# Score maxima, gates and shared units moved between slots, and the mask's load and cast moved in the head

## What was changed

- The score maxima of an image are no longer taken all three at one round of VectorE's ranking: each has its own round, three steps ahead of its exponential. The exponentials go from 8 to 11 steps behind the last score stage. The round for image 3, which lay six rounds early, loses that exception.
- The values' stage (`v`) goes behind the three score stages, and the fixed gap ahead of `t0` is dropped.
- The gates of a tile are made up to a slot (block) earlier, the first ones in block 1 of the tile before, and their transposed rows are loaded a slot earlier. Gates leave the tile's own first block.
- The two shared units of a tile go from its first block to its last (steps 1 and 3), so that a block holds at most 6 units and, with gates, at most 7; their input is loaded correspondingly. Two units of the 16-token tile go four steps earlier.
- In the head, the mask's load is issued ahead of the values' weights, its cast to bf16 comes behind the queries' copy, and 7 identity matmuls more are run (2 ahead of the first transpose, 5 ahead of the position matmul).

```diff
--- before.py
+++ after.py
@@ -70,16 +70,16 @@
 DOWN_LAG = 4
 PREPARE, INVERT = 8, 13
 EXP_AT = {3: 0, 5: 1, 7: 2, 11: 3}
-REST_SPOTS = {(1, 0, 5): (0, "quarter", 0), (1, 0, 8): (1, None, 0), (1, 0, 11): (2, None, 1), (1, 2, 11): (3, "quarter", 1),
-              (1, 3, 11): (4, "quarter", 2), (2, 0, 13): (5, "quarter", 3)}
+REST_SPOTS = {(1, 0, 5): (0, "quarter", 0), (1, 0, 8): (1, None, 0), (1, 0, 11): (2, None, 1), (1, 2, 7): (3, "quarter", 1),
+              (1, 3, 7): (4, "quarter", 2), (2, 0, 13): (5, "quarter", 3)}
 RIDES = [(1, 0), (1, 1), (1, 2), (1, 3)]
 REST_SLOT = 12, 3
 REST_DOWNS = {OCT * block_no(t, g) + o + DOWN_LAG for t, g, o in REST_SPOTS}
 assert len(REST_SPOTS) == REST_UNITS
 
 
-STAGES = ["embed", "turn_x", "q", "k", "v", "s0", "s1", "s2", "t0", "t1", "t2", "mix", "turn_o", "proj", "turn_h"]
-GAP = {"turn_x": 4, "t0": 9, "turn_o": 4, "turn_h": 4}
+STAGES = ["embed", "turn_x", "q", "k", "s0", "s1", "s2", "v", "t0", "t1", "t2", "mix", "turn_o", "proj", "turn_h"]
+GAP = {"turn_x": 4, "turn_o": 4, "turn_h": 4}
 PERIOD = 58
 AHEAD = 3
 FREE = {None: [0, 2, 4, 6, 8, 10, 12, 14], 0: [1, 5, 7, 9, 11, 13, 15], 1: [1, 5, 7, 13],
@@ -96,7 +96,7 @@
 
 def exp_steps(s2):
 
-    return [step for step in range(s2 + 8, s2 + 16) if step % OCT != PREPARE][0:3]
+    return [step for step in range(s2 + 11, s2 + 19) if step % OCT != PREPARE][0:3]
 
 
 def attention_steps():
@@ -105,7 +105,7 @@
     for i in range(AHEAD - 1, IMAGES):
         step = max(at.get((i - 1, "turn_o"), -1) + 1, PERIOD * (i - AHEAD))
         if i < AHEAD:
-            step = 3 - GAP[REST_OF[0]] + 1
+            step = 2
         for stage in REST_OF if i < AHEAD else STAGES:
             if stage != "embed":
                 step += GAP.get(stage, 2)
@@ -140,9 +140,10 @@
 
     spots = {(0, 0, 0): (1, 1), (0, 0, 1): (1, 2), (1, 0, 9): (2, None)}
     for i in range(AHEAD, IMAGES):
-        rounds = 2 * ROUNDS * (ATT_PE[i, "s2"] + 5 - 8) // OCT + 2 * (2 * ROUNDS)
-        block, r = divmod(rounds - (ROUNDS // 2 if i == AHEAD else 0), 2 * ROUNDS)
-        spots[block, r // ROUNDS, r % ROUNDS] = i, None
+        for c, step in enumerate(exp_steps(ATT_PE[i, "s2"])):
+            block, r = divmod(2 * ROUNDS * (step - 3 - PREPARE) // OCT + 2 * (2 * ROUNDS), 2 * ROUNDS)
+            assert (block, r // ROUNDS, r % ROUNDS) not in spots
+            spots[block, r // ROUNDS, r % ROUNDS] = i, c
     return spots
 
 
@@ -165,18 +166,12 @@
     return OCT // QUADS * (o % QUADS) + o // QUADS
 
 
-def units_of(m):
-
-    first = [(0, None, 0), (1, None, 1)] if m == 0 else []
-    return first + [(2 + GRP * m + j, GRP * m + j, None) for j in range(GRP)]
-
-
-UNIT_SPOTS = {0: [5, 8, 11, 14], 1: [1, 3, 5, 8, 10, 14], 2: [5, 9, 13, 15], 3: [5, 9, 13, 15]}
+UNIT_SPOTS = {0: [5, 8, 11, 14], 1: [5, 8, 10, 14], 2: [5, 9, 13, 15], 3: [5, 9, 13, 15]}
 TAIL_SPOTS = [5, 7, 9, 11]
 SPARED = [5, 8, 11, 15]
-GATE_SPOTS = {0: {1: (3, 0), 3: (3, 1)}, 1: {}, 2: {1: (0, 0), 3: (0, 1), 11: (1, 0)}, 3: {1: (1, 1), 3: (2, 0), 11: (2, 1)}}
-REST_GATES = {3: (2, 0), 7: (2, 1)}
-EARLY_SPOTS = {(2, 6): (0, 0), (2, 12): (0, 1), (3, 1): (1, 0), (3, 3): (1, 1), (4, 1): (2, 0), (4, 3): (2, 1)}
+SHARED_SPOTS = [1, 3]
+FIRST_GATES = {(0, 3): (2, 0), (0, 7): (2, 1), (1, 1): (3, 0), (1, 3): (3, 1)}
+GATE_SPOTS = {0: {}, 1: {3: (0, 0), 12: (0, 1)}, 2: {1: (1, 0), 3: (1, 1), 11: (2, 0)}, 3: {1: (2, 1), 3: (3, 0), 11: (3, 1)}}
 TURN = 3
 FINAL_PE = {9: 0, 11: 1, 15: 2}
 FINAL_ACT = {3: "y", 4: "square", 6: "norm", 10: "zt", 12: "st1", 16: "out"}
@@ -188,15 +183,21 @@
 
 def unit_steps():
 
-    at = {}
+    spots = []
     for n in range(1, LAST + 2):
         t, g = tile_of(n)
-        tm, units = (t if g else t - 1), units_of((g - 1) % BPT)
+        tm, m = (t if g else t - 1), (g - 1) % BPT
         if tm == 0:
             continue
-        spots = TAIL_SPOTS if n > LAST else SPARED if (t, g) == (2, 0) else UNIT_SPOTS[g]
-        for (u, e, half), spot in zip(units, spots):
-            at[OCT * n + spot] = (tm, u, e, half)
+        for j, spot in enumerate(TAIL_SPOTS if n > LAST else SPARED if (t, g) == (2, 0) else UNIT_SPOTS[g]):
+            spots.append((OCT * n + spot, tm, GRP * m + j, None))
+        if (g == 0 and n <= LAST) or (t, g) == (TILES, 2):
+            for half, spot in enumerate(SHARED_SPOTS):
+                spots.append((OCT * n + spot, tm, None, half))
+    at = {}
+    for tm in range(1, TILES + 1):
+        for u, (step, _, e, half) in enumerate(sorted(spot for spot in spots if spot[1] == tm)):
+            at[step] = (tm, u, e, half)
     for (t, g, o), (u, e, half) in REST_SPOTS.items():
         assert OCT * block_no(t, g) + o not in at
         at[OCT * block_no(t, g) + o] = (0, u, e, half)
@@ -205,13 +206,11 @@
 
 def gate_steps():
 
-    at = {OCT * 0 + o: (1,) + pair for o, pair in REST_GATES.items()}
-    at.update({OCT * n + o: (2,) + pair for (n, o), pair in EARLY_SPOTS.items()})
+    at = {OCT * n + o: (1,) + pair for (n, o), pair in FIRST_GATES.items()}
     for n in range(1, LAST + 1):
         t, g = tile_of(n)
-        for o, (b, pair) in GATE_SPOTS[g].items():
-            if (g == 0 or t < TILES) and (t > 1 or g == 0):
-                at[OCT * n + o] = (t if g == 0 else t + 1, b, pair)
+        if t < TILES:
+            at.update({OCT * n + o: (t + 1,) + pair for o, pair in GATE_SPOTS[g].items()})
     return at
 
 
@@ -236,10 +235,10 @@
 assert set(REST_AT) <= REST_DOWNS
 
 BEATS = {9: 2, 11: 1, 14: 3}
-WARM_AHEAD = {(0, "embed"): 5, (0, "turn_x"): 1, (1, "turn_x"): 1, (1, "q"): 2, (0, "mix"): 3, (0, "turn_o"): 2, (0, "proj"): 1,
+WARM_AHEAD = {(0, "embed"): 5, (0, "turn_x"): 3, (1, "turn_x"): 1, (1, "q"): 2, (0, "mix"): 3, (0, "turn_o"): 2, (0, "proj"): 1,
               (0, "turn_h"): 1, (1, "s0"): 3, (1, "t0"): 1, (1, "t1"): 1, (1, "t2"): 1, (1, "mix"): 2, (1, "turn_o"): 4,
               (1, "proj"): 1, (1, "turn_h"): 9, (2, "turn_x"): 1, (2, "s0"): 3}
-WARM_POS, WARM_PACKING, WARM_LAST, WARM_TURN, WARM_UP, WARM_FINAL = 6, 2, 9, 5, 2, (9, 3, 5)
+WARM_POS, WARM_PACKING, WARM_LAST, WARM_TURN, WARM_UP, WARM_FINAL = 11, 2, 9, 5, 2, (9, 3, 5)
 
 EARLY_GATES = [(0, 0, 0), (1, 0, 0), (1, 0, 1), (1, 1, 0), (1, 1, 1)]
 GU_USES = [("gate",) + use for use in EARLY_GATES]
@@ -267,8 +266,13 @@
 
 def last_unit(t, m):
 
-    own = [UNIT_NTH[t, 2 + GRP * m + GRP - 1]]
+    own = [UNIT_NTH[unit[0:2]] for unit in UNIT_AT.values() if unit[0] == t and unit[2] == GRP * m + GRP - 1]
     return max(own + [UNIT_NTH[0, u] for u, e, half in REST_SPOTS.values() if e == "quarter" and RIDES[half] == (t, m)])
+
+
+def last_shared(t):
+
+    return max(UNIT_NTH[unit[0:2]] for unit in UNIT_AT.values() if unit[0] == t and unit[2] is None)
 
 
 def rest_resid_slot(t, g):
@@ -570,12 +574,12 @@
                         build_table(1, 0)
                     elif g == 0:
                         build_table(t, 1)
-                    if g == (1 if t == 1 else 2) and t < TILES:
+                    if g == 1 and t < TILES:
                         sp.wait_ge(gated, pairs_before(t + 1, 0))
                         load_gate(t + 1)
-                    if g == 2 and t < TILES:
-                        sp.wait_ge(gate_up, UNIT_NTH[t, 1])
-                        load_mlp(t + 1)
+                    if g == 1 and t > 1:
+                        sp.wait_ge(gate_up, last_shared(t - 1))
+                        load_mlp(t)
                     if t and (t, g) not in ((1, 0), (1, 1)):
                         load_experts(GRP * g, g % 2, last_unit(t if g >= 2 else t - 1, (g + 2) % BPT))
                     if rest_resid_slot(t, g):
@@ -593,8 +597,8 @@
                 sp.dma_start(text[PATCHES:TOK, 0, :], txt[0]).then_inc(text_in[0], 16)
                 sp.dma_start(bpatch[:], b_patch).then_inc(embed_in, 16)
                 sp.wait_ge(embed_in, 32)
+                sp.dma_start(mask_f, mask_in.rearrange("p h j -> p (h j)")).then_inc(mask_in_s, 16)
                 sp.dma_start(wv[:], w_v).then_inc(v_in, 16)
-                sp.dma_start(mask_f, mask_in.rearrange("p h j -> p (h j)")).then_inc(mask_in_s, 16)
                 load_image(1)
                 sp.dma_start(wo[:], w_o).then_inc(o_in, 16)
                 load_image(2)
@@ -1048,7 +1052,7 @@
                     if (i, stage) == (0, "embed"):
                         act.wait_ge(consts_in, CONSTS)
                         nc.scalar.activation(identb[:], ident[:], ACT.Copy).then_inc(masked, 1)
-                    if (i, stage) == (0, "turn_x"):
+                    if (i, stage) == (0, "q"):
                         act.wait_ge(mask_in_s, 16)
                         nc.scalar.activation(maskb[:].rearrange("p h j -> p (h j)"), mask_f, ACT.Copy).then_inc(masked, 1)
                     if (i, stage) == (0, "k"):
```

## What the kernel has to compute

```python
h = concatenate([patch_embed(x), txt], axis=1)
# attention: 12 heads of 16; token i > 0 does not look at itself
attn = einsum('bihd,bjhd->bhij', q, k) * scale[None, :, None, None]
attn = where(mask, -inf, attn); attn = softmax(attn, -1)
h = h + (einsum('bhij,bjhd->bihd', attn, v) @ w_proj + b_proj)
# feed-forward, on layernorm(h)
y = moe_mlp(hidden, sg_w, su_w, sd_w)                 # shared expert, 384 wide
for i in range(16):
    gate_feature = hidden * pe[i] @ gate_w + gate_b
    gate_weight, gate_idx = top_k(gate_feature, 96)
    gate_weight = softmax(gate_weight)
    gathered = take_along_axis(hidden, gate_idx, -1)
    y = y + moe_mlp(gathered * gate_weight, eg_w[i], eu_w[i], ed_w[i])
yn = layernorm(y) * ln_g + ln_b
out = h + silu(yn @ m1_w + m1_b) @ m2_w + m2_b
```

## Where the time went without the edit

| | |
|---|---|
| median of 2 runs | 2569.22 us (2567.52 to 2570.93) |
| profiled execution, its own time | 2572.58 us |
| its span | 2570.6 us |
| TensorE busy | 2318.4 us (90%) |
| VectorE busy | 2478.6 us (96%) |
| ScalarE busy | 1737.5 us (68%) |
| GpSimd busy | 1793.6 us (70%) |
| granted TensorE clock, mean | 0.932 |

### Profiler output for the unedited kernel

How to read it: one execution, slowest core, us unless ns; L and a number is a source line. 1 busy time by engine, 2 the same in 40 slices (tenths; PEclk the granted TensorE clock), 3 DMA queues, 4 the chain that set the end, 5 groups by cost and what they waited for, 6 DMA issues and landing times.

```text
span 2570.6 us, 49871 instructions
## 1 busy us (share of the span) xinstructions
PE 2318.4 (90%) x12302; PEld 1342.3 (52%) x12302; DVE 2478.6 (96%) x13262; ACT 1737.5 (68%) x4159; POOL 1793.6 (70%) x2168
## 2 busy tenths in 40 slices
PE   8898998999999888989989999898999989989888
PEld 6554554555555554545545555554555555454445
DVE  6998998999999999999999999999999999999993
ACT  4456567676867666667667767667677667767673
POOL 1246676778787777777767777767878778787773
PEclk8789798999999999999999999989999989889998
DMA  4111122222222212122222222221222222222211
GB/s 110 29 23 33 43 52 46 54 50 65 50 57 54 59 41 54 47 52 50 54 53 52 55 48 56 49 51 47 59 56 59 46 51 53 54 47 54 54 43 34
DMA packets 124421, 131.32 MB, mean 51 GB/s; under 512 B 39955, under 2 KB 112670, under 8 KB 124134
## 3 DMA queue, kind: packets, MB, share of 16 engines
q1 hardware_dynamic: 122822, 125.66, 21.4%
q0 software_dynamic: 880, 1.62, 0.2%
q10 hardware_dynamic: 432, 0.86, 0.1%
HBM read 100.22 MB, written 27.87 MB: 50 GB/s over the span
## 4 chain that ended last, share of the span: by engine, by line
PE 38%; DVE 33%; ACT 9%; POOL 8%; DMA 6%; issue 6%; SPq 1%; ACTq 0%; POOLq 0%
DVE idx L720 12%; DVE keys L722 11%; PE ps L1394 10%; DVE vals L716 9%; PE ps L1450 4%; DMA rows<-digit_d 4%; PE ps L1479 4%; PE ps L1356 3%; PE ps L1407 3%; ACT code L919 3%; PE ps L1382 3%; POOL picked L1214 2%; DMA digit_d<-dcode 2%; PE ps L1326 1%; PE ps L1442 1%
## 5 line engine op out<-in xcount | busy, mean ns | idle before, releaser
L720 DVE FIND_INDEX8 idx<-vals,keys 128x8 uint16<-128x192 f32 x2712 | 1258.3, 470 | 0.0
L1214 POOL TENSOR_TENSOR picked<-looked_s,code 128x384 f32<-128x384 f32 (+1 forms) x896 | 881.2, 992 | 450.1 <-ACT looked_s L929 448.8
L722 DVE MATCH_REPLACE8 keys<-vals,keys 128x192 f32<-128x192 f32 x2486 | 1148.6, 462 | 0.0
L716 DVE MAX8 vals<-keys 128x8 f32<-128x192 f32 x2712 | 989.9, 467 | 1.1 <-ACT keys L873 1.1
L929 ACT ACTIVATE looked_s<-ps 128x384 f32<-128x384 f32 (+1 forms) x896 | 441.4, 493 | 597.8 <-PE ps L1394 595.9
L1394 PE MATMUL ps<-code,table 128*128 128x384 f32 (+1 forms) x1824 | 822.7, 534 | 0.0
L919 ACT ACTIVATE code<-ps 128x768 f32<-128x768 f32 (+1 forms) x896 | 726.0, 810 | 103.9 <-PE ps L1382 88.3
L720 DVE MATCH_VALUE_LOAD idx<-vals,keys 128x8 f32 x2712 | 532.8, 196 | 0.0
L722 DVE MATCH_VALUE_LOAD keys<-vals,keys 128x8 f32 x2486 | 473.7, 191 | 0.0
L1382 PE MATMUL ps<-rows,codew 17*128 17x384 bf16 (+1 forms) x1824 | 315.1, 342 | 141.8 <-ACT code L919 73.7
L1394 PEld LDWEIGHTS ps<-code,table 128*128 128x128 f32 x1824 | 307.6, 201 | 190.3 <-issue 150.3
(11 more groups left out here) (182 smaller groups left out, 2468.4 us busy)
## 6 DMA issues: line engine op xcount, KB each, us to landing
wexp<-in_w_exp SPq DMA_DIRECT2D x56, 576.0 KB, 4.4
wdown<-in_w_down SPq DMA_DIRECT2D x56, 576.0 KB, 4.5
digit_d<-dcode SPq DMA_DIRECT2D x56, 384.0 KB, 2.6
rows<-digit_d SPq DMA_DIRECT2D x220, 96.0 KB
table<-norm_d SPq DMA_DIRECT2D x448, 3.0 KB
patch<-in_patches SPq DMA_DIRECT2D x16, 108.0 KB, 4.7
norm_d<-hs SPq DMA_DIRECT2D x16, 84.8 KB
tok_d<-h SPq DMA_DIRECT2D x16, 84.8 KB
```

The costliest lines, as they stand in the source:

```text
L716: nc.vector.max(vals[:, n % 3, e, at], from_keys[:, e, :]).then_inc(chain, 1)
L720: found = nc.vector.max_index(idx[:, par, e, at], vals[:, n % 3, e, at], from_keys[:, e, :])
L722: nc.vector.match_replace(from_keys[:, e, :], vals[:, n % 3, e, at], from_keys[:, e, :], NEG).then_inc(chain, 1)
L1214: nc.gpsimd.tensor_tensor(picked[:, o % PICKS, w], looked_s[:, o % 4, w], code[:, o % 4, 1, w], ALU.mult).then_inc(picked_ready, 1)
```

## Expected

The prediction took VectorE's ranking to bound the kernel, with only its idle time to win: 2569.2 us less 19 us of waits for scores and 1 us in the head gave 2549 us, range 2538 to 2566.

## Measured

Faster: a run takes 1.1% less time than it did.

The changed kernel took 2538.19 us (median of 2 runs, 2537.46 to 2538.92) against 2569.22 us: a ratio of 0.9888, 95% interval 0.9848 to 0.9928, or 31 us less. In a second set, with 4 runs of it and 8 of the kernel before, it was 2541.15 against 2572.34 us, ratio 0.9889 (0.9856 to 0.9922).

The account below looks back on a forecast made before the run.

Parts of the forecast that it names:

- The keys made it wait 1.1 us in all, so gates a slot earlier give it nothing directly: Ranking on VectorE: it hardly stops for keys, 1.1 us in all, so earlier gates win nothing directly.
- The wait for the scores nearly all goes because each maximum is asked for later: VectorE's 35.6 us wait for scores: about 9 us in the head stays, the other 26.7 us should nearly all go.
- image 3's wait of 10 us: VectorE's longest wait for scores, 10.0 us, placed at 205 to 250 us: image 3's maxima are asked for six rounds early.
- I take 19 us of the 27: Of some 27 us VectorE runs ahead, 19 us reach the end, as TensorE, ScalarE and GpSimd follow with little slack.
- 21.5 us of ScalarE's waits for ranks: Sign of the followers' little slack: ScalarE waited only 21.5 us, 6 times, for finished ranks.
- 1 us less: Head: more identity products win 1 to 2 us, later values' weights give back about 1; 1 us taken, less tail losses.
- the granted clock of 0.81: Head, queries' and keys' matmuls: half of the stretch near the lower level; lifting the clock may be worth 1 to 2 us.
- The load of the gates' rows makes the issuing engine wait: Strongest way to slower: late ranks' codes, TensorE waiting 2 us in each of 13 tiles, 2595 us; over 2% slower 0.02.

## Looking back

### Why the prediction was right, and which term was too small

The prediction said 2549 us, from 2538 to 2566, and a small gain; 2538.19 us was measured, ratio 0.9888 (0.9848 to 0.9928), and 2541.15 us in a second set beside a kernel before of 2572.34 us. The direction and the place were right; the term for how much of VectorE's idle time reaches the end was too small, and a gain in the tail was not foreseen. The first median lies only 0.2 us inside the range. (The followers are TensorE, ScalarE and GpSimd, which use VectorE's ranks and make the scores and keys that it reads next.)

**The main cause.** VectorE's ranking sets the time. From its first MAX8 to its last rank it needs 2429.5 us of work and, before, waited 27 us more for attention scores; with the change it waits for nothing there, and this stretch went from 2456.8 to 2429.3 us, 27.5 of the 33.5 us between the two profiled spans. Eight traces of seven kernels show the same sum, to within 1.1 us: 2429.5 us and whatever VectorE waited.

**"The keys made it wait 1.1 us in all, so gates a slot earlier give it nothing directly."** This was the weak step. It was read from a kernel in which the wait for scores came first and hid the next one. With the maxima, the score stages and the exponentials moved alone, and gates and units left as they were, the kernel took 2554.4 us (ratio 0.9934, 0.9901 to 0.9966), and in its profiled execution, the longest of ten, VectorE waited 20.4 us for keys, 11.5 us at once (in the median execution it waited, by estimate, some 14 us for scores and keys together): it now ran up to 33 us ahead of ScalarE's use of its ranks (20 us before), and a tile's first gate, which is placed 7 steps ahead of need (19 us, at 43 us for a block of 16 steps), comes late then. With two of a tile's gates brought a slot forward on top of that, the trace had no wait for keys left and the time was 2545.6 us (ratio 0.9910, 0.9879 to 0.9942).

**"The wait for the scores nearly all goes because each maximum is asked for later."** It went, but asking later was not the only way. With gates and units moved alone, and the maxima asked for as early as before, the time fell to 2552.9 us (ratio 0.9938, 0.9913 to 0.9962), and the wait for scores also fell, from 26.8 to 7.3 us in its shortest execution, or some 14 us by estimate in the median one. The scores came sooner there, since the followers were less late (3 us at block 3 where it was 15 us). In that trace image 3's wait of 10 us was gone without its exception, the maxima asked for six rounds early, being touched. The other way round, removing that exception alone showed no clear difference (ratio 0.9981, 0.9947 to 1.0014); whether it is worth nothing or some 5 us is open. How the 16 us of gates and units divide between the shared units' new place and the gates' was not tried apart.

**"I take 19 us of the 27", because the followers have little slack.** This is the mis-sized term: the ranking stretch became 27.5 us shorter, where the prediction counted on 19. The slack was judged by 21.5 us of ScalarE's waits for ranks. But the followers may run late by a good part of a block (43 us), 33 us in one trace, and it costs only if something that VectorE reads comes from their late part. The change took away what VectorE read too soon, and being late then cost nothing: in a second trace of the changed kernel the followers were up to 21 us late, as much as before, and VectorE waited for nothing. By the last ranking they had caught up in every trace (0 us late at the last block). ScalarE's waits for ranks rose from 21.5 to 55.8 us, so it had more time to spare, not less.

**The head, "1 us less".** It was 0.4 us longer. The prediction hoped that more identity products (matmuls that only keep TensorE busy) would lift the granted clock of 0.81 at 15 to 24 us, where the queries' and keys' matmuls run; it was 0.82, and 1.00 in a second trace of the changed kernel. It also took 0.81 for half of the stretch at the lower level, but between the levels 0.5 and 1 it is 38%. TensorE, of the kernel before:

```profile
15.12 4.56 PE L1299 MATMUL ps<-xt,wqk 128*128 128x113 f32 x24 [0.45 <-ACT xt L804]
21.20 2.14 PE L1280 MATMUL ps<-wpatch,patch 128*36 128x192 f32 x12
```

and of the changed one:

```profile
14.82 2.93 PE L1303 MATMUL ps<-xt,wqk 128*128 128x113 f32 x24 [0.45 <-ACT xt L808]
19.49 0.88 PE L1311 MATMUL ps<-wv,xt 128*113 128x192 f32 x4 [1.74 <-DMA wv<-in_w_v]
20.63 3.82 PE L1284 MATMUL ps<-wpatch,patch 128*36 128x192 f32 x12
```

In this trace queries and keys got faster and image 1's embedding slower by as much (in the second one they took 2.93 and 2.14 us). That the added products did the first is not shown: with the old head 2.93 us stands in three of six traces too. What the new order of loads costs is shown: the values' weights, now loaded behind the mask, made TensorE wait 1.74 us, and 1.55 in the second trace. The start of the ranking varies by more than all this, from 46.4 to 49.8 us over the traces; the head's part was not run alone.

**The tail, not in the sum.** It became 6.4 us shorter (66.9 to 60.5 us). 3.0 us of that is the last block's digits on VectorE, where one step met a run of GpSimd instructions before and not after (0.26 us in the changed kernel):

```profile
2504.40 3.63 DVE L692 TENSOR_SCALAR dcode<-idx 128x384 bf16<-128x384 uint16 x1
```

3.4 us is TensorE's clock: before, TensorE idled 6.53 us for the last rows, which are made from these digits, and ran the next matmuls at half pace (1.51 us for eight). In the changed kernel it idled 0.34 us:

```profile
2484.37 0.33 PE L1386 MATMUL ps<-rows,codew 17*128 17x384 bf16 x2 [0.34 <-DMA rows<-digit_d]
2484.64 0.85 PE L1411 MATMUL ps<-picked,place 128*32 128x384 f32 x8
```

With the kernel before and its idle time filled by identity products, the matmuls behind it ran at full pace and the rest of the kernel was 3.2 us shorter. The two parts go together in the traces. In the four where that step was held up, TensorE waited 6.5 to 7.8 us for the last rows in three, and in the fourth this wait was the one that was filled; the tail was 66.4 to 67.1 us; in the four where it was not, TensorE waited at most 2.2 us and the tail was 60.5 to 61.2 us. One of these four has the maxima moved alone, with the shared units in their old place, so that their new place is not needed for the short tail. It may make it surer: GpSimd then paused 1.6 us around the end of the last rank in three of three traces, and 0.45 us in that one, just enough for the two short steps. This was not tried alone.

**"The load of the gates' rows makes the issuing engine wait", 2595 us.** Nothing of it was seen: TensorE's waits for rows fell, over the whole span from 66.8 to 28.7 us.

### What to carry to other kernels

Where one engine is busy 96% of the time and feeds others, its idle time is the prize, and here it was paid out in full once every input that it needs from its followers was made with more lead than the followers were late. Look at all such inputs at once: the waits of a profile show only the one that comes first, and the next can stand behind it at nearly its full size (26.8 us for scores, then 20.4 us for keys). Set a trace beside the median of its kernel before counting its waits: one execution here had, by estimate, 14 us more of them than the median one. The kernel whose bound engine did not wait was also steadier: its six runs lie within 6.1 us, 31 runs of the kernel before within 26 us, and the 8 taken beside four of the six within 18 us.

### What the hardware showed that was not expected

**Longer runs have a lower mean clock.** Over the 31 runs of the kernel before, the time and TensorE's mean granted clock go against each other (correlation -0.76; 2557.06 us at 0.941, 2582.85 at 0.930). A lower clock could make the followers later and VectorE's waits longer, but longer waits could also leave TensorE idle and so lower its clock; which comes first is not shown. The changed kernel took 2543.55 us at 0.937.

**Recorded durations of the ranking instructions moved without any change of pace.** Of VectorE, part of a round of two experts in the middle of the kernel before (start, busy us):

```profile
999.64 0.48 DVE L720 FIND_INDEX8 idx<-vals,keys 128x8 uint16<-128x192 f32 x1
999.91 0.20 DVE L722 MATCH_VALUE_LOAD keys<-vals,keys 128x8 f32 x1
999.97 0.47 DVE L722 MATCH_REPLACE8 keys<-vals,keys 128x192 f32<-128x192 f32 x1
1000.23 0.21 DVE L720 MATCH_VALUE_LOAD idx<-vals,keys 128x8 f32 x1
```

and in the changed kernel:

```profile
999.87 0.34 DVE L724 FIND_INDEX8 idx<-vals,keys 128x8 uint16<-128x192 f32 x1
1000.13 0.06 DVE L726 MATCH_VALUE_LOAD keys<-vals,keys 128x8 f32 x1
1000.19 0.33 DVE L726 MATCH_REPLACE8 keys<-vals,keys 128x192 f32<-128x192 f32 x1
1000.45 0.60 DVE L720 MAX8 vals<-keys 128x8 f32<-128x192 f32 x2
```

Starts lie equally far apart in both (0.26 to 0.27 us from a find to the next load), while every duration is 0.14 us longer in the first. The difference overlaps with the next instruction. It comes and goes between executions of one kernel and within one: the mean of FIND_INDEX8 was 386 ns in the first trace of the changed kernel and 351 ns in the second, and a round of two experts took 1.83 us in all eight traces. So a group's sum can fall by 219 us and the engine's busy time by 3: the pace is read from starts.

**VectorE's small TENSOR_SCALARs stood still behind GpSimd.** A TENSOR_SCALAR from uint16 that takes 0.26 us took 3.63 to 3.68 us in four of the eight traces, and in all four it ended some 0.12 us after the last of four large GpSimd TENSOR_TENSORs (96x256 and 128x384), though GpSimd went on at once with a small one of 128x4 (in the kernel with the maxima moved and two gates early the fourth ended at 2479.88 us, the TENSOR_SCALAR at 2480.00). The ranking was not held up so: its rounds took 1.83 us throughout, with GpSimd busy 70% of the span. The Trainium skill, page "SBUF — State Buffer", section "SBUF: two separate sides", says that VectorE, in a two-port mode or with two inputs in SBUF, and GpSimd share a pair of ports as "an exclusive lock, not a bandwidth split", which the one that starts first has for the whole instruction. The traces agree that one side blocks fully, if the TENSOR_SCALAR ran in such a mode, which they do not tell; beyond the page they show that VectorE did not get in between four GpSimd instructions that followed each other without a gap.

**TensorE came out of an idle stretch at the lower level.** Before, it idled 6.53 us for the last rows, to 2514.5 us. From 2509 to 2515 us the granted clock was 0.61, which is a mix of its two levels (1.2 and 2.4 GHz), and from 2514.5 to 2519 us, with TensorE busy again, it was 0.50, the lower one. Two other traces had such a wait (6.5 and 7.8 us) and 0.50 behind it; behind one of 2.2 us it was 1.00. The Trainium skill, page "TensorE: Matmul & The Clock Gate", part 1, says that a monitor gates the clock by how busy TensorE has been; the traces agree, with 1.00 granted also where the same wait was filled or had gone.
